# Two convolution loads moved ahead of table stores in SyncE's order, in a fused deformable-convolution kernel

**Profiler page.** How to read it: one execution, slowest core, us unless ns; L and a number is a source line. 1 busy time by engine, 2 the same in 40 slices (tenths; PEclk the granted TensorE clock), 3 DMA queues, 4 the chain that set the end, 5 groups by cost and what they waited for, 6 DMA issues and landing times. The chain is left out here.

```text
span 8109.1 us, 206173 instructions
## 1 busy us (share of the span) xinstructions
PE 6568.7 (81%) x64859; PEld 4511.5 (56%) x64859; DVE 6683.2 (82%) x14740; ACT 4960.9 (61%) x9659; POOL 5265.0 (65%) x6320
## 2 busy tenths in 40 slices
PE   6699979999999999999999957777777777777770
PEld 2488867777776767677777734443434343434340
DVE  7677779898898989898888858887878888878883
ACT  3222268898888889898888844444445444444441
POOL 1111157776777777777777747777777777777770
PEclk8899989998999999999989978888988888888885
DMA  5444468787888878887878858788778787878778
GB/s 211 165 120 120 120 165 195 185 200 175 191 192 185 193 180 200 185 199 184 189 185 187 193 148 262 241 255 248 245 241 261 241 253 245 255 247 250 237 217 334
DMA packets 736829, 1682.84 MB, mean 208 GB/s; under 512 B 83765, under 2 KB 156727, under 8 KB 724095
## 3 DMA queue, kind: packets, MB, share of 16 engines
q1 hardware_dynamic: 490383, 871.11, 43.3%
q0 software_dynamic: 208496, 731.38, 29.4%
q10 hardware_dynamic: 36864, 67.13, 2.3%
HBM read 1441.40 MB, written 227.90 MB: 206 GB/s over the span
## 5 line engine op out<-in xcount | busy, mean ns | idle before, releaser
L1795 POOL DMA_INDIRECT f_got<-columns,f_index x2304 | 2332.6, 1012 | 832.0 <-issue 736.2
L1880 DVE SCALAR_TENSOR_TENSOR f_samp<-f_got,f_wts,f_samp 128x128 f32<-128x128 f32 x6912 | 1960.2, 348 | 310.4 <-ACT f_samp L1656 235.6
L948 POOL TENSOR_TENSOR s_prodp<-s_prodp 128x384 f32<-128x384 f32 (+1 forms) x2048 | 1495.6, 730 | 695.6 <-DVE s_prodp L1197 441.3
L1025 PEld LDWEIGHTS s_ps_s<-s_fx,s_tent 64*128 64x128 f32 x24576 | 1586.7, 202 | 561.4 <-issue 317.6
L1025 PE MATMUL s_ps_s<-s_fx,s_tent 64*128 64x96 f32 x24576 | 1760.9, 293 | 131.3 <-ACT s_tent L1089 54.2
L1084 ACT ACTIVATE s_dist<-s_px,s_jcol 128x512 f32<-128x512 f32 x2304 | 1633.2, 709 | 36.8 <-issue 24.2
L1089 ACT ACTIVATE s_tent<-s_dist 128x512 f32<-128x512 f32 x2304 | 1429.1, 621 | 175.5 <-PE s_ps_s L1025 112.7
L1197 DVE TENSOR_TENSOR s_prod<-s_ps_s,s_roww 128x768 f32<-128x768 f32 x1280 | 1200.3, 949 | 200.7 <-PE s_ps_s L1025 169.8
L1210 DVE TENSOR_REDUCE s_samp<-s_prod 128x128 f32<-128x768 f32 x1280 | 1205.8, 943 | 0.0
L1197 DVE TENSOR_TENSOR s_prodp<-s_ps_s,s_roww 128x768 f32<-128x768 f32 x1024 | 972.6, 950 | 203.5 <-PE s_ps_s L1025 113.7
L1731 ACT ACTIVATE f_sampt<-f_ps_t 128x512 f32<-128x512 f32 x576 | 342.6, 595 | 1169.8 <-PE f_ps_t L1584 1147.5
(11 more groups left out here) (206 smaller groups left out, 7862.4 us busy)
## 6 DMA issues: line engine op xcount, KB each, us to landing
s_px<-px_pos SPq DMA_DIRECT2D x1152, 512.0 KB, 6.7
f_got<-columns,f_index POOLq DMA_INDIRECT x2304, 4.2
columns<-o_zeros POOLq DMA_DIRECT2D x64, 544.5 KB, 5.0
y<-f_y ACTq DMA_DIRECT2D x128, 256.0 KB, 4.1
columns<-f_turned SPq DMA_DIRECT2D x224, 128.0 KB
o_win<-off SPq DMA_DIRECT2D x66, 330.0 KB, 5.2
s_fx<-fx SPq DMA_DIRECT2D x128, 160.0 KB, 7.4
ym_pos<-o_ym POOLq DMA_DIRECT2D x65, 288.0 KB, 2.4
```

The costliest lines, as they stand in the source:

```text
L948: nc.gpsimd.tensor_tensor(row(to, wide), row(to, wide), row(by, wide), ALU.add).then_inc(add_s, 1)
L1025: ins = nc.tensor.matmul(at(slice(0, C)), tent[own, l % TENTS, t * 128:(t + 1) * 128], fx[own, j, r0:r0 + count, g:g + CPG], start=True, s ...
L1795: pool.indirect_dma_start(got[:, g, t], None, table, bass.IndirectOffsetOnAxis(index[:, j, q:q + 1], 1)).then_inc(got_ld[g], 16)
L1880: ins = nc.vector.scalar_tensor_tensor(out, src, w, out, ALU.mult, ALU.add)
```

**Old kernel.**

| what | before |
|---|---|
| time, median of 3 runs | 8088.03 us (8087.59 to 8093.43) |
| the profiled execution's own time | 8110.78 us |
| its span | 8109.1 us |
| PE busy | 6568.7 us (81%) |
| DVE busy | 6683.2 us (82%) |
| ACT busy | 4960.9 us (61%) |
| POOL busy | 5265.0 us (65%) |
| mean granted TensorE clock | 0.89 |

**Task.**

```python
# layer 0 (a first deformable convolution) gives x, then
h = _gn(x)                                     # normalised per image and group
offset = conv3x3(h, w_off, b_off)              # 18 channels: a shift (y, x) for each of 9 taps
d_out = deform_conv3x3(h, offset, w_d, b_d)    # 4 corners of each shifted tap gathered, weighed, summed
out = relu(batchnorm(conv3x3(h, w1, b1), g1, beta1))
out = batchnorm(conv3x3(out, w2, b2), g2, beta2)
x = x + relu(d_out + out)
```

**Modification.** In SyncE's program the loads of the two convolution windows leave the head of the slot in which they are used. Slot 0 of each image still loads its own two windows at its head. Every slot but the last loads the windows of the next slot: window e = 0 before the slot's first table store, window e = 1 between the first store and the second. The waits of the loads (`conv_free`: `norm` has read the buffer's former content) go with them. No other engine's program is changed.

```diff
+            def load_conv(n, c, s, e, second):
+                u = (2 * s + e) % STRIPS
+                sp.wait_ge(conv_free, 16 * n + 2 * s + e + 1)
+                sp.sem_inc(spare, 1)
+                src = rows_of(y1, 2 * c + s // 4, u, 1) if second else rows_of(d["x1"], 2 * c + s // 4, u, 0)
+                sp.dma_start(window(conv_x[:, e], u), src).then_inc(conv_ld[e], 16)
+
             def slot(n, c, s, second, tables):
-                for e in range(2):
-                    u = (2 * s + e) % STRIPS
-                    sp.wait_ge(conv_free, 16 * n + 2 * s + e + 1)
-                    sp.sem_inc(spare, 1)
-                    src = rows_of(y1, 2 * c + s // 4, u, 1) if second else rows_of(d["x1"], 2 * c + s // 4, u, 0)
-                    sp.dma_start(window(conv_x[:, e], u), src).then_inc(conv_ld[e], 16)
+                if s == 0:
+                    for e in range(2):
+                        load_conv(n, c, s, e, second)
                 if tables or s + 2 < STRIPS:
                     sp.wait_ge(win_free, STRIPS * n + s + 1)
                     sp.sem_inc(spare, 1)
                     load_taps(n + 1 if s + 2 >= STRIPS else n, (s + 2) % STRIPS)
-                if tables:
-                    if s == 0:
-                        for q in range(2):
-                            load_table(n, q)
-                    for q in TABLE_STRIPS[s]:
-                        store_table(n, q)
+                if tables and s == 0:
+                    for q in range(2):
+                        load_table(n, q)
+                strips = TABLE_STRIPS[s] if tables else ()
+                for e in range(2):
+                    if s + 1 < STRIPS:
+                        load_conv(n, c, s + 1, e, second)
+                    if e < len(strips):
+                        store_table(n, strips[e])
```

**Outcome.** Change in run time: -0.4%.

| what | before | after |
|---|---|---|
| time, median of 5 runs | 8093.43 us (8087.59 to 8099.19) | 8060.26 us (8044.77 to 8071.65) |
| the profiled execution's own time / span | 8110.78 / 8109.1 us | 8071.65 / 8069.6 us |
| first gather to last gather (starts) | 4814.1 to 7893.9: 3079.8 us | 4820.5 to 7857.3: 3036.8 us |
| GpSimd's wait for indices (DVEq) | 50.8 us, 22 times | 5.2 us, 17 times |
| ScalarE's wait for convolution windows | 142.8 us, 15 times | 1.3 us, once |

The ratio is 0.996, 95% interval 0.9945 to 0.9974: 33 us less by the medians, 21 to 45 by the interval.

What follows compares the result with a forecast made beforehand. GpSimd was taken to set the pace where the change acts; its 50.5 us of index waits, less 21 gaps of 0.36 us, gave 43 us and a forecast of 8045 us, 0.5% faster, range 8034 to 8070.

Steps and rivals of the forecast that it cites:

- The main cause: Slots 1 and 4: windows asked for ahead make indices about 10 us earlier, covering the 7.28 us late gather; 43 us gained.
- a gap of 0.36 us: GpSimd, between gathers: 832.0 / 2304 us of idle time stays at each of the 21 places where it waited for indices.
- Most of ScalarE's wait was slack: ScalarE's 14 window waits, 132.7 us together: mostly slack of VectorE and ScalarE, only GpSimd's 50.5 us reach the end.
- No later wait took it back: GpSimd after the removed index waits: no later wait cancels the 43 us, as it is already busy or issuing nearly everywhere.
- The strongest way to no gain: GpSimd's 2304 gathers: windows landing amid other transfers add 20 ns to each, eating 46 us and leaving 8091 us.
- a delay of VectorE costs time only where GpSimd in the end waits for it: VectorE beside the gathers: it has room, so only GpSimd's index waits count, 50.5 us in 21 waits, the longest 7.4 us.

**Why the prediction was right, and the step that missed.**

The forecast was a gain of 43 us through GpSimd, to 8045 us, in a range of 8034 to 8070. The time is 8060.26 us, inside the range.

**The main cause, as forecast.** The gather phase runs in 64 slots, 8 for each of 8 images, and in a slot VectorE makes the indices of the next strip's gathers. In that phase GpSimd's 2304 gathers follow one another with 0.3 us between them, and the phase ends when they do. Before the change GpSimd waited for late indices, 50.8 us in all, 41.0 of it at strip 2 of images 1 to 6 (6.2 to 7.4 us each). The indices of strip 2 are made in slot 1, and VectorE was late there since SyncE asked for the first convolution window of slot 1 only behind both table stores of slot 0, and ScalarE, whose output VectorE needs there, sat idle 8 to 12 us for it. With the change, which asks for that window ahead of both stores, the index wait is 5.2 us, in pieces of 0.3, and the gather phase went from 3079.8 to 3036.8 us: 43.0 us less, the size forecast (45.2 us less idle time of GpSimd ahead of gathers, 3.3 us more time in them; the idle time ahead of the first gather, outside the phase, was 1.1 us longer). With only the windows of slot 1 asked for ahead, the kernel kept 40.8 of those 43.0 us, and with only the first window of each slot ahead all of them (3036.6 us).

**A term taken a little too large.** The forecast let a gap of 0.36 us, 832.0 / 2304, stay at each of 21 places and took it from the 50.5 us of index waits seen in its window, which left 43. But 83.7 of those 832.0 us lie ahead of the first gather, and the index waits are in them too; the gap that stays is 0.30 us, and the same sum gives 44.

**Most of ScalarE's wait was slack, as forecast.** ScalarE's waits for windows summed to 142.8 us and the phase gained 43.0. With the windows of slot 1 alone asked for ahead, ScalarE still waited 67.1 us in slot 4, and the index wait was 9.7 us. The difference goes with how early the indices are: from the end of the instruction that makes them to the first gather that uses them the changed kernel's timelines give 2.0 to 4.8 us for strip 1, made in slot 0, but 9.0 to 10.4 us for strip 4, made in slot 3 (images 1 to 6; 1.7 us is the floor, where GpSimd waits). By these leads a delay of 10 us after slot 3 is nearly covered, after slot 0 it is not. The forecast counted both slots alike and took the total, so this did not hurt the sum. Why slot 0 has so little slack was not tested.

**No later wait took it back, as forecast.** ScalarE's wait for gathered data grew from 226.4 to 397.9 us between 5000 and 7800 us, but behind GpSimd, not ahead of it.

**The strongest way to no gain did not come.** It was that the windows, landing amid other transfers, would make each gather 20 ns longer and eat 46 us; the gathers took 3.3 us more in all, between 1 and 2 ns each.

**The size in the time.** 33 us by the medians (21 to 45 by the interval) stand against 43 in the phase. The two profiled executions differ by 39.5 us in their spans: 43.0 in the gather phase, less 6.4 by which the first gather came later, plus 2.9 behind the last one. The code ahead of the gather phase is the same in all these kernels, and yet its first gather started between 4789.6 and 4826.8 us in eight profiled executions. Against such scatter the missing 10 us can't be put down to the change.

**The step that missed: "a delay of VectorE costs time only where GpSimd in the end waits for it".** VectorE also slows GpSimd with no wait at all. With 20 additions of two operands in SBUF, 5.45 us, put into each of 16 places on VectorE where the changed kernel has the indices 9.0 to 11.5 us ahead of their first gather, the kernel was 0.5% slower than the kernel before; GpSimd's idle time stayed (788.0 us) and 16 gathers stretched from about 1 us to over 5. With 19 `scalar_tensor_tensor` instructions, 5.07 us, instead, the gather phase was 65 us longer than with the change alone. The kernel before has the same on a small scale: 44 gathers took 1.5 us or more, at most 2.45, each beside one of the 128 runs of `mix`, VectorE's row mixing for the plain convolution. One of them in the timelines of VectorE and GpSimd:

```profile
6484.96 1.45 DVE L1891 TENSOR_TENSOR f_mixed<-f_act 128x264 f32<-128x264 f32 x4
...
6485.19 2.06 POOL L1795 DMA_INDIRECT f_got<-columns,f_index  x1 [0.30 <-DVE f_samp L1880]
```

The change adds no work to VectorE, so the forecast did not suffer from it; for a change that does, this step would have given a wrong sum.

What remains open: with only the windows of slot 4 asked for ahead the gather phase of the one profiled execution was 22.0 us shorter, with 14.0 us less index wait, yet the time did not move (ratio 1.0003, 0.9982 to 1.0025). That execution was the fastest of its kernel's ten runs. In it the waits at strip 2 of images 1 to 6 came to 30.4 us in place of 41.0, though the windows of slot 1 stood where they had stood before. Whether this is an effect of slot 4 or scatter between executions is not settled, and so the 43.0 us of the phase, from one execution of each kernel, are not sure to the microsecond either. That the index wait goes rests on more: it is 5 to 10 us in each of the three kernels with the first window of slot 1 ahead and nothing added to VectorE.

**What to carry to other kernels.**

Find the engine that has nearly no idle time but its own gaps, and count only the waits that stop it: here 142.8 us of ScalarE's waits were worth 43. A load that stands behind a store in one engine's order waits for whatever the store waits for; ask for what the next stage needs first ahead of it, and mind that of two equal delays the one before which there is less slack does the damage. Before adding work to VectorE beside gathers issued by GpSimd, look at the gathers' own durations, not at GpSimd's waits alone.

**What the runs showed of the hardware.**

An indirect gather issued by GpSimd takes 0.95 us here at the median. Beside an unbroken run of VectorE instructions with two float32 operands in SBUF a gather can be held until the run is over: 7.62 us under 5.45 us of additions and 1.45 us of `mix`, 5.80 us under a run of 5.07 us of `scalar_tensor_tensor` and the same `mix`, 2.06 us under `mix` alone. The first two are of kernels to which work that nothing reads was added on VectorE just ahead of `mix`: 20 additions of 128x192, or 19 `scalar_tensor_tensor` instructions of 128x128. At each of the 40 places with such work one gather was held, and that one ended 0.82 to 0.83 us after `mix`.

It was not always the first gather to start inside the run. In the `scalar_tensor_tensor` runs those that started up to 0.69 us into the run took 0.95 to 1.05 us, and the next one was held; in the additions one that started 0.04 us into the run was held, and one that started 1.01 us into it was not. `mix` alone held a gather in 44 of its 128 runs in the kernel before. What decides which gather is held was not tried.

The Trainium skill, page "SBUF — State Buffer", section "Who interferes with whom", says that a VectorE instruction with two SBUF inputs contends with a GpSimd instruction that reads SBUF. The same page, section "Summary: rules for kernel authors", says that the second of the two to issue then blocks until the first is through. The held gathers, whose indices lie in SBUF, agree, and they add that the block goes on over a whole run of such instructions; the gathers that started inside a run and took their usual time do not, and there the measurement decides.

The taps, too, are `scalar_tensor_tensor` instructions, in runs of four, with a wait on a semaphore between the runs, and gathers beside them mostly take 0.95 to 1.07 us; why these pass was not tried.
